# The low halves of the last layer's weights made on VectorE inside the first feed-forward, not on GpSimd behind it

## The chip, the cores and the metric

The kernel runs on all 8 cores of one Trainium2 chip. Each core computes one of the eight batch entries (256 tokens of 256 features) with its own copy of the same program, and the cores exchange nothing. The metric is the device time in microseconds of the slowest core. The three timed runs of the kernel before gave 195.15, 195.33 and 195.89 us; the median is 195.33 us.

## The reference, cut to what matters

```python
def layernorm(x): return (x - mean(x)) / sqrt(var(x) + 1e-5)

x = x + tanh(g_xattn[0]) * cross_attention(layernorm(x), ctx, mask, Wq, bq, Wk, bk, Wv, bv)   # 16 heads of 16
# first feed-forward: each of 8 experts takes its top 64 of 256 tokens
h = silu(x_in @ w_gate.T) * (x_in @ w_up.T)          # inner size 1024
x = x + tanh(g_ffn[0]) * scatter_add(gating * (h @ w_down.T))
x = x + tanh(g_xattn[1]) * causal_attention(layernorm(x), ctx, ctx)      # no projections
# last feed-forward, dense over the experts
shared = swiglu(fx @ w_shared_in) @ w_shared_out
hid    = swiglu(fx @ w1_shared)
routed = sum_e wdense[:, e] * (hid @ w2[e])          # wdense: top 2 of 8 by softmax
x = x + tanh(g_ffn[1]) * (shared + routed)
```

## The kernel before

The program is written by hand, engine by engine: each engine has one block of code that it runs in order, and semaphores order the engines among each other. No scheduler moves anything. It has four stages, one behind the other: cross attention (layer 0), the first feed-forward, causal attention (layer 1) and the last feed-forward.

**The first feed-forward** runs over 8 chunks (`CHUNKS`), two for each pair of experts. For chunk j TensorE (PE) does the gate product, turns the hidden block of the chunk before by transposes, does the up product and then the down product (`gate_or_up`, `turn_hidden`, `go_down`, `scatter`; L999, L1010, L1023, L1030). ScalarE (ACT) applies silu to the gate (L492) and copies the turned block out of PSUM (L501). VectorE (DVE) multiplies with the up product (L695) and, in every second chunk, copies the result of a pair out of PSUM (L701, for the last pair L704). The weights come through a ring in SBUF of 4 slots for gate and up (`gu_s`) and 5 slots for down (`wd_s`), all by one DMA queue that SyncE (SP) issues in order (L306, L309); a slot is loaded again when `up_ps` or `down_ps` says that PE is done with it.

**The last weights.** The last feed-forward multiplies in a rounded 32-bit format, with each weight split in a high part (the weight rounded) and a low part (weight minus high part), and three products for each (`PART_PRODUCTS`). The weights are cut into seven pieces (`PIECES`): four quarters of `w2` (128x1024 elements each), `wsi` and `w1` (128x1024 each) and `wso` (128x512). The raw weights and both parts lie over slots of the ring, since the ring is dead after the first feed-forward. So SP loads `w2` when the first five down chunks are done (L311) and the other three when seven up products are done (L314). Behind its last copy of the feed-forward ACT makes the seven high parts (L513). GpSimd (POOL) then makes the seven low parts (L408): in its queue they stand behind `rstd(2)`, the two small operations that give the reciprocal deviation for the norm of layer 1 (L338, L339), and ahead of `rstd(3)`, the same for the norm of the last feed-forward. PE waits for all seven low parts (`w_lo`) only ahead of the first product of the last feed-forward (L1078).

**From the first feed-forward to causal attention.** DVE adds the scattered result to `xs` (L706), takes the moments (L539, L542), waits for `rstd(2)`, and normalizes in two operations of 128x256 straight into the queries `q32` (L547). Then `parts` splits the queries in three bf16 parts, each half of the heads apart: high part (L254, for the second half L259), rest (L257), middle part (L261), low part (L262). ACT writes further copies of these (L427, L430). When both are done for the first half of the heads, PE turns the queries in 32 transposes (`turn_q`, L783), which DVE and ACT copy out (L556, L446), and attention begins: scores for the maxima (L813), maxima on DVE (L569, L570), and the first negative maxima of four heads into `mparts` (L578). `keep_warm` (L770) are matmuls on zeros that PE runs at each step of the norm.

Of the kernel before, what the change touches and what calls it, by code (L numbers as in the profile page):

```python
# [10 lines left out]
ALU = mybir.AluOpType  # L11
# [7 lines left out]
P = 128  # L19
# [11 lines left out]
NE1 = 8  # L31
# [67 lines left out]
def build_program(nc, x, ctxT, ctx, mask, g_xattn, g_ffn, wq, wk, wv, bq, bk, bv, gate0, gate_up, down,  # L101
                  ws_in, w1s, ws_out, w2, wg1, gbias, out):
    with ExitStack() as keep:
# [3 lines left out]
        def sb(name, shape, dt=F32, where=keep):  # L107
            return where.enter_context(nc.sbuf_tensor(name, shape, dt))
# [25 lines left out]
        rs = [sb(f"rs{i}", [P, 2, TT]) for i in range(4)]  # L134

        q32, rq = sb("q32", [P, NH, TT, W]), sb("rq", [P, NH, TT, W])
        k32, rk = sb("k32", [P, NH, TT, W]), sb("rk", [P, NH, TT, W])
        q_nat = sb("q_nat", [P, NH, TT, ROWS[0]], BF16)
        k_nat = sb("k_nat", [P, NH, TT, ROWS[0]], BF16)
        q_t = sb("q_t", [P, NH, S], BF16)  # L140
        k_t = [sb(f"k_t{i}", [P, NH, S], BF16) for i in range(2)]
        v_aug = [sb(f"v_aug{i}", [P, TT, NH, 2 * W]) for i in range(2)]
# [6 lines left out]
        o_nat = k32[:].rearrange("p h t w -> p (h t w)").rearrange("p (t h w) -> p t h w", t=TT, w=W)
# [32 lines left out]
        wsi_s, w1_s, wso_s = (sb(n, [P, DT, m]) for n, m in (("wsi_s", 2 * H1), ("w1_s", 2 * H1), ("wso_s", D)))
        sb("rest_of_slot_2", [P, 4 * DT * HALF - DT * (4 * H1 + D)])
        wsi_p, w1_p, wso_p = ([sb(f"{n}_{p}", [P, DT, m], F32R) for p in ("hi", "lo")]
                              for n, m in (("wsi", 2 * H1), ("w1", 2 * H1), ("wso", D)))
        sb("rest_of_slot_d0", [P, 4 * DT * HALF + 2 * IT * D - 2 * DT * (4 * H1 + D)])
        xn3_p = [sb(f"xn3_{p}", [P, DT, S], F32R) for p in ("hi", "lo")]
        hid_p = [[sb(f"hid{i}_{p}", [P, 2, S], F32R) for p in ("hi", "lo")] for i in range(2)]
        hid = [sb(f"hid{i}", [P, 2, S]) for i in range(2)]
        w2_s = sb("w2_s", [P, 2, NE1, D])  # L190

        ps = keep.enter_context(nc.psum_tensor("ps", [P, 8, 512], F32))

# [37 lines left out]
        stored = sem("stored")  # L231
        zeros_ok, bias_ok, x2_ok = sem("zeros_ok"), sem("bias_ok"), sem("x2_ok")

        PIECES = [(w2_s[:, k, e:e + 4, :], [q[:, k, e:e + 4, :] for q in w2_p]) for k in range(2) for e in (0, 4)]
        PIECES += [(w[:], [q[:] for q in p]) for w, p in ((wsi_s, wsi_p), (w1_s, w1_p), (wso_s, wso_p))]

        N_CONST_FIRST, N_CONST = 6, 22
# [48 lines left out]
        @block.sync  # L286
        def _(sp):
            sp.dma_start(ctxT_s[:], ctxT).then_inc(loaded["ctxT"], 16)
            sp.dma_start(wk_s[:], wk).then_inc(loaded["wk"], 16)
            sp.dma_start(xs[:], x).then_inc(loaded["x"], 16)  # L290
            sp.dma_start(bk_s[:], bk.partition_broadcast(P)).then_inc(loaded["bk"], 16)
            sp.dma_start(wq_s[:], wq).then_inc(loaded["wq"], 16)
            sp.dma_start(maski[:], mask).then_inc(loaded["mask"], 16)
            for dst, src in ((graw[:, 0:2], g_xattn), (graw[:, 2:4], g_ffn)):
                sp.dma_start(dst, src.partition_broadcast(P)).then_inc(loaded["gains"], 16)
            for dst, src in ((bq_s, bq), (bv_s, bv)):
                sp.dma_start(dst[:], src.partition_broadcast(P)).then_inc(loaded["bias"], 16)
# [5 lines left out]
            for j in range(CHUNKS):  # L303
                if j >= GU_SLOTS:
                    sp.wait_ge(up_ps, j - GU_SLOTS + 1)
                sp.dma_start(gu_s[j % GU_SLOTS][:], gate_up[j]).then_inc(gu_in[j % GU_SLOTS], 16)  # L306
                if j >= WD_SLOTS:
                    sp.wait_ge(down_ps, j - WD_SLOTS + 1)
                sp.dma_start(wd_s[j % WD_SLOTS][:], down[j]).then_inc(wd_in[j % WD_SLOTS], 16)  # L309
            sp.wait_ge(down_ps, WD_SLOTS)  # L310
            sp.dma_start(w2_s[:], w2).then_inc(loaded["w2"], 16)  # L311
            sp.wait_ge(up_ps, CHUNKS - 1)
            for dst, src in ((wsi_s, ws_in), (w1_s, w1s), (wso_s, ws_out)):
                sp.dma_start(dst[:], src).then_inc(loaded["w1"], 16)  # L314
# [7 lines left out]
        def _(pool):  # L322
# [78 lines left out]
                pool.wait_ge(hot_ok, 2 * TT)  # L401
                pool.tensor_tensor(gated[:, t, :, :], onehot[:, t, :, :], bcast(lg[:, t, :], 2, CAP), ALU.mult).then_inc(gated_ok, 1)
            rstd(2, SCALE ** -2)
            for i, (raw, part_of) in enumerate(PIECES):
                pool.wait_ge(w_hi, i + 1)
                if i == 0:
                    pool.wait_ge(up_ps, CHUNKS - 2)
                pool.tensor_tensor(part_of[LO], raw, part_of[HI], ALU.subtract).then_inc(w_lo, 1)  # L408
            rstd(3)


# [1 line left out]
        def _(act):  # L413
# [91 lines left out]
            for i, (raw, part_of) in enumerate(PIECES):  # L505
                if i == 0:
                    act.wait_ge(loaded["w2"], 16)
                    act.wait_ge(up_ps, CHUNKS - 3)
                elif i == 4:
                    act.wait_ge(loaded["w1"], 48)  # L510
                    act.wait_ge(up_ps, CHUNKS)
                    act.wait_ge(down_ps, CHUNKS - 2)
                act.activation(part_of[HI], raw, ACT.Copy).then_inc(w_hi, 1)  # L513
# [21 lines left out]
        def _(dve):  # L535
# [156 lines left out]
            for j in range(CHUNKS):  # L692
# [478 lines left out]
```

## Time and profile before

| | before |
|---|---|
| timed runs, median | 195.33 us |
| profiled execution, span from first to last instruction | 194.4 us (core 2, the slowest; 191.3 to 194.4 over the cores) |
| profiled execution, time of the whole launch | not shown by the page; the median above is 0.93 us over the span |
| busy on core 2: PE, DVE, ACT, POOL | 165.3, 101.1, 63.8, 37.7 us |
| first feed-forward | about 64 to 119 us |
| norm and queries of layer 1 | about 120 to 143 us |
| last feed-forward's products | about 171 to 191 us |

All times of the trace are microseconds from the start of the span, on core 2 where nothing else is said. The chain of waits is the chain of work that ended last: what stands in it sets the end of the program, and time off it costs nothing until it gets onto it.

### The profile page before, as it was taken

How to read it: one execution, taken by the hardware profiler on the slowest of the kernel's cores; microseconds unless marked ns; L12 is line 12 of the kernel's file. 1: busy time of each engine (PE TensorE's matmuls, PEld its weight loads, DVE VectorE, ACT ScalarE, POOL GpSimd, SP SyncE). 2: the span in 40 equal slices, each digit the busy share in tenths (PEclk: the TensorE clock that was granted, in tenths of full speed). 3: DMA queues.
4: the chain of work that ended last, by engine and by line, in shares of the span. 5: the costliest groups of instructions: out<-in, count | busy, mean ns of one | idle time of the engine just before them, and what ended most of it. 6: DMA issues, size and time to landing. Idle time of an engine off the chain costs nothing.

```text
span 194.4 us, 2878 instructions; the slowest of 8 cores (191.3 to 194.4 us)
## 1 busy us (share of the span) xinstructions
PE 165.3 (85%) x1127; PEld 99.1 (51%) x1127; DVE 101.1 (52%) x247; ACT 63.8 (33%) x102; POOL 37.7 (19%) x57
## 2 busy tenths in 40 slices
PE   6787799997698999999999997533399998899993
PEld 2566646652474344444534454100377864399883
DVE  0459898736498021011210212799949746455654
ACT  2045726671470042220222049411053561243000
POOL 2189940001000400000000000799500000100000
PEclk9979789999979999999999999965559999998888
DMA  5699999999300089999999993000000000000000
GB/s 129 161 241 308 351 330 356 330 325 334 142 3 0 2 236 283 295 330 364 300 351 319 339 340 145 0 0 0 0 0 2 3 0 3 0 0 3 0 27 27
DMA packets 5341, 31.01 MB, mean 159 GB/s; under 512 B 1360, under 2 KB 2000, under 8 KB 3152
## 3 DMA queue, kind: packets, MB, share of 16 engines
q1 hardware_dynamic: 5328, 30.83, 49.1%
q8 instruction: 9, 0.15, 0.3%
q14 instruction: 4, 0.03, 0.1%
HBM read 30.56 MB, written 0.26 MB: 159 GB/s over the span
## 4 chain that ended last, share of the span: by engine, by line
PE 61%; DVE 25%; DMA 4%; POOL 3%; ACT 2%; issue 2%; SPq 1%; POOLq 0%; DVEq 0%; ACTq 0%
PE ps L999 14%; PE ps L1078 10%; PE ps L1023 7%; DMA maski<-in_mask 4%; PE ps L858 3%; PE ps L840 3%; PE ps L783 3%; PE ps L842 3%; DVE q L547 2%; PE ps L1010 2%; PE ps L770 2%; PE ps L1030 2%; DVE q_nat L254 2%; PE ps L976 2%; DVE mx L567 2%
## 5 line engine op out<-in xcount | busy, mean ns | idle before, releaser
L770 PE MATMUL ps<-zerosb 128*128 128x512 bf16 x87 | 27.6, 429 | 11.5 <-DVE q L547 4.0
L999 PE MATMUL ps<-gu_s,k_t 128*64 128x512 f32 x128 | 30.5, 600 | 0.0
L457 ACT ACTIVATE probs<-ps 128x512 f32<-128x512 f32 (+1 forms) x32 | 17.3, 544 | 18.6 <-PE ps L844 10.1
L695 DVE TENSOR_TENSOR probs<-probs,ps 128x512 f32<-128x512 f32 x8 | 5.5, 688 | 34.2 <-PE ps L999 32.7
L338 POOL TENSOR_SCALAR rs<-mv 128x2 f32<-128x2 f32 x4 | 0.8, 193 | 110.0 <-DVE mv L542 110.0
L770 PEld LDWEIGHTS ps<-zerosb 128*128 128x128 bf16 x87 | 8.0, 106 | 24.0 <-DVE q L547 4.5
L840 PE MATMUL ps<-q_t,k_t 99*128 99x256 bf16 (+1 forms) x64 | 15.8, 260 | 0.1
L492 ACT ACTIVATE probs<-ps 128x512 f32<-128x512 f32 x8 | 4.8, 598 | 32.0 <-PE ps L999 32.0
L1023 PE MATMUL ps<-wd_s,probs 128*64 128x256 f32 x128 | 15.2, 381 | 0.0
L842 PE MATMUL ps<-mT,head_row 128*128 128x256 bf16 x64 | 15.0, 260 | 0.0
L999 PEld LDWEIGHTS ps<-gu_s,k_t 128*64 128x64 f32 x128 | 8.3, 136 | 12.4 <-issue 11.7
L1023 PEld LDWEIGHTS ps<-wd_s,probs 128*64 128x64 f32 x128 | 8.9, 137 | 6.7 <-issue 3.1
L783 PE MATMUL ps<-identb,q_nat 128*99 128x128 bf16 (+1 forms) x64 | 6.3, 283 | 7.0 <-DVE q_nat L262 4.7
L408 POOL TENSOR_TENSOR w_lo<-w_s,w_hi 128x1024 fp32r<-128x1024 f32 x5 | 11.8, 2378 | 0.0
L567 DVE TENSOR_REDUCE mx<-ps 128x2 f32<-128x512 f32 x16 | 10.6, 686 | 1.5 <-PE ps L810 1.3
L783 PEld LDWEIGHTS ps<-identb,q_nat 128*99 128x99 bf16 (+1 forms) x64 | 5.8, 176 | 8.4 <-issue 5.6
L756 DVE SCALAR_TENSOR_TENSOR xn<-ps,wd,xn 128x256 f32<-128x256 f32 x14 | 6.8, 484 | 3.2 <-PE ps L1078 2.8
L858 PE MATMUL ps<-probs,v_aug 128*32 128x256 f32 (+1 forms) x128 | 7.7, 358 | 0.4 <-ACT probs L457 0.3
L840 PEld LDWEIGHTS ps<-q_t,k_t 99*128 99x128 bf16 (+1 forms) x64 | 6.2, 97 | 3.2 <-ACT probs L457 1.8
L813 PE MATMUL ps<-k_t,q_t 96*128 96x128 bf16 (+1 forms) x32 | 6.9, 270 | 0.1
L1078 PE MATMUL ps<-w_hi,hid_hi 128*128 128x512 f32 x16 | 6.9, 433 | 0.0
L1078 PE MATMUL ps<-w_hi,hid_lo 128*128 128x512 f32 x16 | 6.9, 433 | 0.0
(207 smaller groups left out, 309.3 us busy)
## 6 DMA issues: line engine op xcount, KB each, us to landing
gu_s<-in_gate_up SPq DMA_DIRECT2D x8, 2048.0 KB, 17.7
wd_s<-in_down SPq DMA_DIRECT2D x8, 1024.0 KB, 18.4
w_s<-in_w SPq DMA_DIRECT2D x1, 2048.0 KB, 13.3
wsi_s<-in_ws_in SPq DMA_DIRECT2D x1, 512.0 KB, 9.4
w_s<-in_w1s SPq DMA_DIRECT2D x1, 512.0 KB, 10.1
ctxT_s<-in_ctxT SPq DMA_DIRECT2D x1, 256.0 KB, 3.1
wk_s<-in_wk SPq DMA_DIRECT2D x1, 256.0 KB, 3.4
xs<-in_x SPq DMA_DIRECT2D x1, 256.0 KB, 4.7
```

The lines of the kernel that those rows point to most:

```text
L408: pool.tensor_tensor(part_of[LO], raw, part_of[HI], ALU.subtract).then_inc(w_lo, 1)
L457: act.activation(probs[g % 2][:, h, 0:width], bank(SCORE_K[h % 2])[:, 0:width], ACT.Exp).then_inc(a["p_ok"], 1)
L567: dve.tensor_reduce(mx[:, :, n], b.rearrange("p (t k) -> p t k", t=TT), AX, ALU.max).then_inc(a["mx_ok"], 1)
L770: pe.matmul(bank(b).rearrange("p (a b) -> p a b", a=4), zerosb[:], bcast(zerosb[:], 1, 4), start=True, stop=True, skip_group_check=True)
L783: last = pe.transpose(bank16(b)[0:rows, hh * S + t * P:hh * S + (t + 1) * P], nat[:, GH * g + hh, t, 0:rows], identb[:])
L813: pe.matmul(b[:, t * P:t * P + (t + 1) * P], q, kt[0:rows, n, 0:(t + 1) * P], start=True, stop=False, skip_group_check=True)
L840: pe.matmul(to, kt[0:rows, n, t * P:(t + 1) * P], q_t[0:rows, n, lo:S], start=True, stop=False, skip_group_check=True)
L842: last = pe.matmul(to, head_row[:, h, :], mT[:, g, lo:S], start=False, stop=layer == 0, skip_group_check=True)
L858: last = pe.matmul(bank(VALUES[g % 2])[32 * hh:32 * hh + 32, lo:S], v_aug[layer][:, t, GH * g + hh, :], probs[g % 2][:, hh, t * S:t * S + ...
L999: last = pe.matmul(bank(banks[j % 2])[64 * e:64 * e + 64, :], xin[:, d, 2 * pair + e, :], gu_s[j % GU_SLOTS][:, w, e, d, :], start=(d == 0 ...
L1023: last = pe.matmul(bank(DOWN)[64 * e:64 * e + 64, 0:D], hT_s[:, j % 2, i, 64 * e:64 * e + 64], wd_s[j % WD_SLOTS][:, e, i, :], start=(c == ...
L1078: last = pe.matmul(dst, stationary(a, k), moving(b, k), start=(k == 0 and i == 0), stop=(k == inner - 1 and i == len(PART_PRODUCTS) - 1))
```

## The change

The low parts are made on DVE, in the chunks 5, 6 and 7 of the first feed-forward, two, two and three pieces behind what DVE does for the chunk anyway. The high parts move on ACT to behind the copies of chunks 4, 5 and 6. For this the raw weights must be in SBUF earlier and can't lie in the ring: three quarters of `w2` get tiles of their own, and the rest is loaded over tiles of layer 0 that are dead by then (`v_aug[0]`, `k32` and `rk` as `k_pair`, `k_nat` as `k_flat`, `ctxT_s`). SP issues these loads, and the down chunk of the fifth ring slot, ahead of the gate and up load of chunk 4 and not at the end. The parts still lie over ring slots, of chunks whose products are done. The space comes from a smaller DMA scratch (`dynamic_dma_scratch_size`). GpSimd keeps only `rstd`.

```diff
+SPLIT_AT = {5: (0, 1), 6: (2, 3), 7: (4, 5, 6)}
...
+        w2_s = [sb(f"w2_s{i}", [P, 4, D]) for i in range(3)]
+        w2_s.append(v_aug[0][:].rearrange("p t h w -> p (t h w)").rearrange("p (e d) -> p e d", e=4))
+        wsi_s = k_pair[:].rearrange("p i h t w -> p (i h t w)").rearrange("p (d m) -> p d m", d=DT)
+        w1_s = k_flat[:, 0:DT * 2 * H1].rearrange("p (d m) -> p d m", d=DT)
+        wso_s = ctxT_s
...
+            for j in range(GU_SLOTS):
+                load_gate_up(j)
+                load_down(j)
+            load_down(GU_SLOTS)
+            for i in range(3):
+                load_w2(i)
+            sp.wait_ge(A[0]["pv_ps"], NG)
+            load_w2(3)
+            sp.wait_ge(A[0]["x_ok"], len(OUT_PARTS))
+            sp.wait_ge(A[1]["kt_ps"], NG)
+            for dst, src in ((wsi_s, ws_in), (w1_s, w1s), (wso_s, ws_out)):
+                sp.dma_start(dst[:], src).then_inc(loaded["w1"], 16)
+            for j in range(GU_SLOTS, CHUNKS):
+                sp.wait_ge(up_ps, j - GU_SLOTS + 1)
+                load_gate_up(j)
                 if j >= WD_SLOTS:
                     sp.wait_ge(down_ps, j - WD_SLOTS + 1)
-            sp.wait_ge(down_ps, WD_SLOTS)
-            sp.dma_start(w2_s[:], w2).then_inc(loaded["w2"], 16)
-            sp.wait_ge(up_ps, CHUNKS - 1)
-            for dst, src in ((wsi_s, ws_in), (w1_s, w1s), (wso_s, ws_out)):
-                sp.dma_start(dst[:], src).then_inc(loaded["w1"], 16)
+                    load_down(j)
...
             rstd(2, SCALE ** -2)
-            for i, (raw, part_of) in enumerate(PIECES):
-                pool.wait_ge(w_hi, i + 1)
-                if i == 0:
-                    pool.wait_ge(up_ps, CHUNKS - 2)
-                pool.tensor_tensor(part_of[LO], raw, part_of[HI], ALU.subtract).then_inc(w_lo, 1)
             rstd(3)
...
                 act.activation(hT_s[:, j % 2, :, :], bank(HT[j % 2]).rearrange("p (i s) -> p i s", i=IT), ACT.Copy).then_inc(hT_ok, 1)
+                for i in SPLIT_AT.get(j + 1, ()):
+                    raw, part_of = PIECES[i]
+                    if i < 4:
+                        act.wait_ge(loaded["w2"], 64)
+                        act.wait_ge(up_ps, 5)
+                    else:
+                        act.wait_ge(loaded["w1"], 48)
+                        act.wait_ge(up_ps, 7)
+                        act.wait_ge(down_ps, 4)
+                    act.activation(part_of[HI], raw, ACT.Copy).then_inc(w_hi, 1)
...
                     dve.tensor_copy(y_s[:, pair % 2, :], bank(DOWN)[:, 0:D]).then_inc(y_ok, 1)
+                for i in SPLIT_AT.get(j, ()):
+                    raw, part_of = PIECES[i]
+                    dve.wait_ge(w_hi, i + 1)
+                    dve.wait_ge(up_ps, 6 if i < 4 else 7)
+                    dve.tensor_tensor(part_of[LO], raw, part_of[HI], ALU.subtract).then_inc(w_lo, 1)
...
-    nc = bacc.Bacc("TRN2", target_bir_lowering=False, num_devices=1)
+    nc = bacc.Bacc("TRN2", target_bir_lowering=False, num_devices=1, dynamic_dma_scratch_size=1024)
```

DVE in the last chunks of the first feed-forward, before. `probs` holds the hidden block here, and `wq_s` the result of a pair of experts; the rows go from chunk 5 to the addition to `xs`:

```order
L695 TENSOR_TENSOR probs<-probs,ps 128x512 [waits up_ps,silu_ok] x2
L701 COPY wq_s<-ps 128x256 [waits scat_ps,down_ps]
L695 TENSOR_TENSOR probs<-probs,ps 128x512 [waits up_ps,silu_ok]
L704 COPY wq_s<-ps 128x256 [waits scat_ps,down_ps]
L706 TENSOR_TENSOR xs<-xs,ps 128x512 [waits scat_ps]
```

The same place now (L695 is L712 here, L701 and L704 are L718 and L726; L723 is the new subtraction):

```order
L712 TENSOR_TENSOR probs<-probs,ps 128x512 [waits up_ps,silu_ok]
L723 TENSOR_TENSOR w_lo<-w_s,w_hi 128x1024 [waits up_ps,w_hi] x2
L712 TENSOR_TENSOR probs<-probs,ps 128x512 [waits up_ps,silu_ok]
L718 COPY wq_s<-ps 128x256 [waits scat_ps,down_ps]
L723 TENSOR_TENSOR w_lo<-w_s,w_hi 128x1024 [waits up_ps,w_hi]
L723 TENSOR_TENSOR w_lo<-v_aug,w_hi 128x1024 [waits up_ps,w_hi]
L712 TENSOR_TENSOR probs<-probs,ps 128x512 [waits up_ps,silu_ok]
L723 TENSOR_TENSOR wsi_lo<-k_pair,wsi_hi 128x1024 [waits up_ps,w_hi]
L723 TENSOR_TENSOR w_lo<-k_flat,w_hi 128x1024 [waits up_ps,w_hi]
L723 TENSOR_TENSOR wso_lo<-ctxT_s,wso_hi 128x512 [waits up_ps,w_hi]
L726 COPY wq_s<-ps 128x256 [waits scat_ps,down_ps]
```

Seven subtractions moved in between the multiplications and copies of chunks 5, 6 and 7; the last three stand ahead of the copy of the last pair.

SP's queue behind the loads of chunk 3, before (`gu_s` is gate and up, `wd_s` down; the first two rows are the loads of chunk 6):

```order
L306 DMA gu_s<-in_gate_up 128x4096 [waits up_ps]
L309 DMA wd_s<-in_down 128x2048 [waits down_ps]
L306 DMA gu_s<-in_gate_up 128x4096 [waits up_ps]
L309 DMA wd_s<-in_down 128x2048 [waits down_ps]
L311 DMA w_s<-in_w 128x4096 [waits down_ps]
L314 DMA wsi_s<-in_ws_in 128x1024 [waits up_ps]
L314 DMA w_s<-in_w1s 128x1024
L314 DMA wso_s<-in_ws_out 128x512
```

And now, from the down load of chunk 3 to that of chunk 5:

```order
L314 DMA wd_s<-in_down 128x2048 x2
L317 DMA w_s<-in_w 128x1024 x3
L317 DMA v_aug<-in_w 128x1024 [waits pv_ps_0]
L330 DMA k_pair<-in_ws_in 128x1024 [waits kt_ps_1,x_ok_0]
L330 DMA k_flat<-in_w1s 128x1024
L330 DMA ctxT_s<-in_ws_out 128x512
L311 DMA gu_s<-in_gate_up 128x4096 [waits up_ps] x2
L314 DMA wd_s<-in_down 128x2048 [waits down_ps]
```

The loads of the last weights moved from the end of the queue to ahead of the gate and up load of chunk 4, two of them behind waits on layer 0 and on the turning of layer 1's keys.

## Rows read from the trace of the kernel before

**Rows 1.** Cores: span, mean granted TensorE clock.

```profile
core 0: 193.6 us, clock 0.929
...
core 2: 194.4 us, clock 0.913
```

**Rows 2.** Chain of waits in order of time: start us, us, what.

```profile
123.56 4.78 DVE q L547 x2
128.36 2.33 DVE q_nat L254
130.72 2.44 DVE rq L257
...
137.90 1.37 DVE q_nat L262
139.41 3.62 PE ps L783 x32
...
146.28 0.18 DVE mparts L578
```

**Rows 3.** Timeline of POOL, 123 to 139 us: start us, us, operation.

```profile
123.49 9.39 POOL L408 TENSOR_TENSOR w_lo<-w_s,w_hi 128x1024 fp32r<-128x1024 f32 x4
...
137.68 1.30 POOL L408 TENSOR_TENSOR wso_lo<-wso_s,wso_hi 128x512 fp32r<-128x512 f32 x1
```

**Rows 4.** Timeline of DVE, second half of the heads, from 139 us.

```profile
139.19 0.41 DVE L257 TENSOR_TENSOR rq<-q,q_nat 128x256 f32<-128x256 f32 x1
139.63 0.30 DVE L261 CAST q_nat<-rq 128x256 bf16<-128x256 f32 x1
139.97 0.43 DVE L262 TENSOR_TENSOR q_nat<-rq,q_nat 128x256 bf16<-128x256 f32 x1
```

**Rows 5.** DVE by line and form: busy us, mean ns of one, idle before.

```profile
L547 DVE TENSOR_SCALAR xn<-xs,mv,rs 128x256 f32<-128x256 f32 x6 | 2.2, 408 | 2.2 <-POOL rs L339 2.2
...
L748 DVE TENSOR_TENSOR hid_lo<-hid,hid_hi 128x512 fp32r<-128x512 f32 x2 | 1.4, 693 | 1.4 <-ACT hid_hi L531 1.4
```

**Rows 6.** Timeline of DVE, chunks 5 to 7, 101 to 119 us.

```profile
101.07 0.69 DVE L695 TENSOR_TENSOR probs<-probs,ps 128x512 f32<-128x512 f32 x1 [3.82 <-PE ps L999]
...
108.17 0.69 DVE L695 TENSOR_TENSOR probs<-probs,ps 128x512 f32<-128x512 f32 x1 [6.42 <-PE ps L999]
...
109.83 0.42 DVE L701 COPY wq_s<-ps 128x256 f32<-128x256 f32 x1 [0.97 <-PE ps L1023]
...
114.07 0.69 DVE L695 TENSOR_TENSOR probs<-probs,ps 128x512 f32<-128x512 f32 x1 [3.82 <-PE ps L999]
...
119.12 0.42 DVE L704 COPY wq_s<-ps 128x256 f32<-128x256 f32 x1 [4.36 <-PE ps L1023]
```

**Rows 7.** Timeline of ACT, 99 to 121 us.

```profile
99.12 0.60 ACT L501 ACTIVATE probs<-ps 128x512 f32<-128x512 f32 x1
...
112.12 0.60 ACT L501 ACTIVATE probs<-ps 128x512 f32<-128x512 f32 x1
...
115.51 0.60 ACT L501 ACTIVATE probs<-ps 128x512 f32<-128x512 f32 x1 [2.79 <-PE ps L1010]
...
117.53 3.88 ACT L513 ACTIVATE w_hi<-w_s 128x1024 fp32r<-128x1024 f32 x4
```

**Rows 8.** Timeline, keys of layer 1 on PE, load of chunk 4 on SP.

```profile
52.66 3.44 PE L783 MATMUL ps<-identb,k_nat 128*96 128x128 bf16 x32
...
67.59 0.33 SPq L306 DMA_DIRECT2D gu_s<-in_gate_up  x1
```

**Rows 9.** Windows: PE, PEld, DVE, ACT, POOL busy us, PEclk, DMA share, GB/s.

```profile
22.00:25.00 3.00, 3.00 (x23) 2.09 (x21) 2.36 (x5) 2.85 (x3) 2.85 (x4) 0.52 1.04 369
122.00:127.00 5.00, 1.98 (x8) 0.42 (x6) 3.90 (x5) 1.82 (x3) 4.36 (x4) 1.00 0.00 0
139.40:145.00 5.60, 5.59 (x46) 5.07 (x47) 2.77 (x8) 3.27 (x4) 0.00 (x0) 0.50 0.00 0
171.40:190.70 19.30, 19.30 (x104) 17.16 (x105) 12.21 (x36) 3.95 (x6) 0.00 (x0) 0.87 0.02 8
```

More of the change, by code:

```diff
@@ L136, in build_program @@
         q32, rq = sb("q32", [P, NH, TT, W]), sb("rq", [P, NH, TT, W])
-        k32, rk = sb("k32", [P, NH, TT, W]), sb("rk", [P, NH, TT, W])
+        k_pair = sb("k_pair", [P, 2, NH, TT, W])
+        k32, rk = k_pair[:, 0], k_pair[:, 1]
         q_nat = sb("q_nat", [P, NH, TT, ROWS[0]], BF16)
-        k_nat = sb("k_nat", [P, NH, TT, ROWS[0]], BF16)
+        k_flat = sb("k_flat", [P, NH * TT * ROWS[0] // 2])
+        k_nat = k_flat[:].bitcast(BF16).rearrange("p (h t r) -> p h t r", h=NH, t=TT)
         q_t = sb("q_t", [P, NH, S], BF16)
@@ L148, in build_program @@
         rden = sb("rden", [P, TT, NH])
[L149 removed]
+        o_nat = k32.rearrange("p h t w -> p (h t w)").rearrange("p (t h w) -> p t h w", t=TT, w=W)
         tokens = xs[:].rearrange("p t (h w) -> p t h w", w=W)
@@ L181, in build_program @@
         w2_p = [sb(f"w2_{p}", [P, 2, NE1, D], F32R) for p in ("hi", "lo")]
[L182 to L186, printed above, removed]
+        wsi_p, w1_p = ([sb(f"{n}_{p}", [P, DT, 2 * H1], F32R) for p in ("hi", "lo")] for n in ("wsi", "w1"))
         xn3_p = [sb(f"xn3_{p}", [P, DT, S], F32R) for p in ("hi", "lo")]
@@ L189, in build_program @@
         hid = [sb(f"hid{i}", [P, 2, S]) for i in range(2)]
-        w2_s = sb("w2_s", [P, 2, NE1, D])
+        sb("rest_of_slots_3_d0_d1", [P, 4 * DT * HALF + 4 * IT * D - 8 * DT * S])
+        sb("rest_of_slot_d2", [P, 2 * IT * D])
+        wso_p = [sb(f"wso_{p}", [P, DT, D], F32R) for p in ("hi", "lo")]
         ps = keep.enter_context(nc.psum_tensor("ps", [P, 8, 512], F32))
@@ L232, in build_program @@
         zeros_ok, bias_ok, x2_ok = sem("zeros_ok"), sem("bias_ok"), sem("x2_ok")
-        PIECES = [(w2_s[:, k, e:e + 4, :], [q[:, k, e:e + 4, :] for q in w2_p]) for k in range(2) for e in (0, 4)]
+        PIECES = [(w2_s[i][:], [q[:, i // 2, i % 2 * 4:i % 2 * 4 + 4, :] for q in w2_p]) for i in range(4)]
         PIECES += [(w[:], [q[:] for q in p]) for w, p in ((wsi_s, wsi_p), (w1_s, w1_p), (wso_s, wso_p))]
@@ L302, in _, with load_gate_up, load_down, load_w2 @@
             sp.dma_start(gb1[:], gbias.partition_broadcast(P)).then_inc(loaded["gate1"], 16)
-            for j in range(CHUNKS):
-                if j >= GU_SLOTS:
-                    sp.wait_ge(up_ps, j - GU_SLOTS + 1)
+            def load_gate_up(j):
                 sp.dma_start(gu_s[j % GU_SLOTS][:], gate_up[j]).then_inc(gu_in[j % GU_SLOTS], 16)
+            def load_down(j):
+                sp.dma_start(wd_s[j % WD_SLOTS][:], down[j]).then_inc(wd_in[j % WD_SLOTS], 16)
+            def load_w2(i):
+                sp.dma_start(w2_s[i][:], w2[:, i // 2, i % 2 * 4:i % 2 * 4 + 4, :]).then_inc(loaded["w2"], 16)
+            for j in range(GU_SLOTS):
[13 more added lines that the diff above has]
+                load_gate_up(j)
                 if j >= WD_SLOTS:
                     sp.wait_ge(down_ps, j - WD_SLOTS + 1)
-                sp.dma_start(wd_s[j % WD_SLOTS][:], down[j]).then_inc(wd_in[j % WD_SLOTS], 16)
-            sp.wait_ge(down_ps, WD_SLOTS)
-            sp.dma_start(w2_s[:], w2).then_inc(loaded["w2"], 16)
-            sp.wait_ge(up_ps, CHUNKS - 1)
-            for dst, src in ((wsi_s, ws_in), (w1_s, w1s), (wso_s, ws_out)):
-                sp.dma_start(dst[:], src).then_inc(loaded["w1"], 16)
+                    load_down(j)
             for t in range(TT):
@@ L501, in _ @@
                 act.activation(hT_s[:, j % 2, :, :], bank(HT[j % 2]).rearrange("p (i s) -> p i s", i=IT), ACT.Copy).then_inc(hT_ok, 1)
-            table(ACT.Exp, 1)
[L505 to L513, printed above, removed]
+                for i in SPLIT_AT.get(j + 1, ()):
[8 more added lines that the diff above has]
+                    act.activation(part_of[HI], raw, ACT.Copy).then_inc(w_hi, 1)
+            table(ACT.Exp, 1)
             act.wait_ge(A[1]["q32_ok"], TT)
```

## The prediction

> **What bounds the kernel now.** I read the cores first: core 2 is the slowest at 194.4 us, core 0 stands at 193.6 [rows 1], so all of them have to get faster for the time to fall. Then the chain of waits, in order of time. Between the first feed-forward and causal attention it is DVE's alone for 15.8 us: from 123.56, when the reciprocal deviation is there, to 139.41, when PE starts to turn the queries. There the reader sees operations on tiles of 128x256 that take 2.3 to 2.4 us each: two norms in 4.78, then four operations of `parts` of which the first two are shown, then the fifth at 1.37 [rows 2].
>
> The same operations have other prices elsewhere. Right behind 139.19 the second half of the heads goes through `parts` in 0.41, 0.30 and 0.43 us [rows 4]; a norm operation of the same size is 408 ns where the mean of six is taken [rows 5]. So DVE is slowed about six times, and only for a stretch. The timeline of POOL gives the stretch: its low parts begin at 123.49, seven of them back to back, and the last ends at 138.98 [rows 3]. The first DVE operation that begins after that has the short price. ACT and PE have next to nothing to do there. I take it that DVE's operations wait for POOL's, one for one, and that this holds the chain.
>
> **What the change removes.** All seven POOL operations leave this stretch; POOL keeps the two small ones of `rstd` that end before 123.56. The first half's chain, priced by rows without POOL beside them: two norms at 0.41 (0.82), high part 0.30 (as L261, the same form), rest 0.41, high part of the second half 0.30, middle part 0.30, low part 0.43. That is 2.56 us. Between the rows of [rows 4] lie 0.03 and 0.04 us, so five gaps add 0.2: 2.76 us. It ends at 126.32 and not at 139.27 (137.90 + 1.37), and PE follows 0.14 behind as now [rows 2]. **Saved: 12.95 us.** What is late next: ACT's copies need the rest (at about 125.2) and 0.43 to 0.65 us each, so they are done near 125.7, ahead of DVE. The warming matmuls on PE take 0.8 us at each of the last three steps, at most until 126.1. The second half of the heads needs 1.2 us more of DVE, until 127.5, as it did before in the shade of the transposes. The unknowns are small here: the floor of the chain is 2.5, and a ceiling of 3.5 if the casts of strided tiles cost half as much again, so 12.2 to 13.2.
>
> **The clock.** From 139.40 to 145.00 TensorE was granted 0.50, the 1.2 GHz level, and it was busy 5.59 of 5.60 us; before it the engine had stood nearly idle behind DVE [rows 9]. From the start of the transposes (139.41) to the first `mparts` (146.28) it took 6.87 us [rows 2]. In 122 to 127, where PE has the warming matmuls, the grant is still 1.00 [rows 9]. With the wait gone PE comes to the transposes at the full level. Upper bound: the 3.62 us of transposes halve (1.81), and some 0.3 us of the first scores: 2.1. Lower bound: nothing, since in layer 0, in the same pattern of short work and turning, 22 to 25 us were granted 0.52 [rows 9]. The transposes will begin at full level and part of the stretch may lose it. I take 1.3 us, a bit over half, because the start of the transposes is surely in the good part.
>
> **What the change adds on DVE.** The low parts cost DVE 693 ns for 128x512 with the same operands and output type [rows 5] against 0.41 for 256 columns [rows 4], so 0.28 per 256 columns: 1.25 us for 1024. Three gaps take them [rows 6]. Chunk 5: DVE is free at 101.76 and two pieces end at 104.3; the next multiplication is due at 108.17. Chunk 6: free after the pair's copy at 110.25, two pieces end at 112.75; due 114.07. Chunk 7: free at 114.76, 1.25 + 1.25 + 0.69 end at 117.95; due for the last copy at 119.12. Spare 3.9, 1.3 and 1.2 us: **cost nothing**, hidden by PE's products. What is queued behind each piece is the next multiplication, for which PE's `turn_hidden` waits, and for chunk 7 the last pair's copy, which is on the chain. Bound from above: at POOL's 2.35 us a piece (9.39 for four, [rows 3]) the last copy would come at about 121.6, 2.5 late. Bound from below: nothing.
>
> **On ACT** the high parts take 0.97 each [rows 7]. Behind the copy of chunk 4 (99.12 + 0.60) two end at 101.7, and DVE has its first at 100.7, before it is free. The last three begin at 112.72 and end at 115.3 to 115.6; the next thing in ACT's queue is the copy that now begins at 115.51. At worst 0.1 late, and PE has eight down products before it needs that copy: nothing. The 5.7 us of high parts that ACT did behind 117.53 were not on the chain.
>
> **On SP and the DMA queue** the last weights come 36 us and more earlier. SP's queue now waits on the turned keys (52.66 + 3.44 = 56.10) before it gets to chunk 4, whose own wait ends at 67.59 [rows 8]: 11.5 us spare. The added early loads are 4.25 MB, behind the chunks 0 to 3 in the same queue, and the late loads are gone, so no chunk comes later. Nothing.
>
> **The sum.** 194.4 - 12.95 - 1.3 + 0 = 180.15 us of span; the median of the timed runs lies 0.93 over the profiled span, and I keep that: **181.1 us**. The rest of the program moves as a block.
>
> **Rivals.**
>
> *The clock falls during the transposes all the same.* Then the stretch from the transposes to `mparts` costs 6.87 again, the clock term is 0, and the time is 182.4. For it: the 22 to 25 window. Against it: 122 to 127 at 1.00 with less PE work than the new stretch has. Beside this stands a rule of the Trainium skill, TensorE: Matmul & The Clock Gate, Part 4: PE-mode transpose: transposes don't count as busy for the clock the way matmuls do. By that rule this rival is what happens on most cores; the trace agrees as far as the transposes after 139.4 ran at 0.50 throughout.
>
> *The clock of the last stage.* The products of 171.40 to 190.70 had a mean grant of 0.87 on core 2 [rows 9], 19.30 us for what would be 16.8 at the full level. This is neither of the two levels, and it came late in the stage. If it hits a core like core 0 as well, which had 193.6 [rows 1] and now would stand at 179.35 + 0.93 = 180.3, it adds 2.5: 182.8; from the first product on at 0.81 (my estimate of its level, since 0.87 is a mean with full grant at the start) 3.9: 184.2. The Trainium skill, same page, section Seeing it yourself, says that with three cores of a die in dense matmuls a limiter takes the whole die to 13/16. If it spares all cores, core 0 is the slowest and 180.3 the time.
>
> *The subtractions are slower than their row.* At 2.35 us each, 183.6, as worked out above.
>
> *DVE's slowness in 123 to 139 is not POOL's doing*, but comes with the queries' tiles or this place. Then the chain keeps its 15.8 us and the time is 195.3. Against it stands the jump from 2.4 to 0.41 for L257 on the same tiles, at the end of POOL's last operation [rows 2, 3, 4].
>
> *Slower than before: what slows DVE is a second operand from SBUF beside any busy engine, ACT too.* Then the subtractions are slow where they now stand. The three gaps hold 6.4 + 3.8 + 4.4 = 14.6 us and the pieces count 6.5 full ones, so at t us each the feed-forward grows by 6.5 t - 14.6. The gain of 14.25 is eaten at t = 4.4 us. At six times their row, 7.5 us, the kernel takes about 34 us more than forecast: 215. Against it: the 693 ns row has two SBUF operands, and ACT was at work in 117.53 to 121.4 while DVE's copy at 119.12 took its usual 0.42 [rows 6, 7]; nothing in the trace speaks for it but the size of the slowdown.
>
> **How the numbers follow.** My forecast, with 179.7 to 182.0 around it for the chain's bounds and half of the clock's: 0.60. Clock falls in the transposes: 0.17. Limiter on the slowest core: 0.12, half of it under 183.4. Slower subtractions: 0.06, half under 183.4. Not POOL: 0.03. Slower by two SBUF operands: 0.02. The range of 179.7 to 183.4 holds 0.86 of that by my count; I don't make it narrower since the clock is decided anew on each core. A measurement of this kernel can tell about 0.5% from no change. Faster by over 0.5%: 0.95; within: 0.03; slower: 0.02.
>
> **What would show it.** In the profile after: no POOL operation of this kind anywhere. The norms and `parts` of layer 1 at 0.3 to 0.43 us, and some 2.9 us from the end of `rstd(2)` to the first transpose. Seven subtractions on DVE of 1.25 us (the last 0.69) between 101 and 118 us, and the last pair's copy still at 119.1, with PE at its present pace from 64 to 119. The grant at 1.00 when the transposes begin; from there to `mparts` 5 to 6 us. It is wrong if DVE's operations stay above 1 us there, if the copy at 119.1 comes later, or if a chunk's load is waited for.

## The result, and the profile after

The changed kernel takes 180.53 us, median of four runs (180.51, 180.52, 180.53 and 183.0), against 195.25 us for the kernel before on the same chip: a ratio of 0.9239, 95% interval 0.9192 to 0.9286. The forecast was 181.1 us in a range of 179.7 to 183.4. The ratio, and below the medians and ranges too, leave out runs in which the cores of one die had a lower clock and took over 1% longer than those of the other, here those of 183.0 and 180.53.

The profiled execution took 180.52 us, 1.72 over its slowest core's span of 178.8 us. The slowest core is now core 1; core 2, the slowest before [rows 1], is among the fastest at 176.3 us:

```profile
core 1: 178.8 us, clock 0.964
```

The chain of waits from the last pair's copy to the first maxima parts, to be laid beside [rows 2] (start us, us, what; L564 was L547, L261 was L254, L264 was L257, L805 was L783):

```profile
118.91 0.43 DVE wq_s L726
...
120.56 0.70 DVE xs L728
...
123.34 0.75 DVE q L564 x2
124.11 0.31 DVE q_nat L261
124.44 0.43 DVE rq L264
...
125.89 1.06 PE ps L805 x16
...
130.76 0.18 DVE mparts L595
```

From the norm, right behind `rstd(2)`, to the first transpose it is 2.55 us (125.89 - 123.34), where it was 15.85. The chain gives two ACT copies as the last link, but the second of them is for the other half of the heads, and PE's first transpose doesn't wait for it. It waits for the low part, which ended at 125.74, 0.15 ahead of PE as before. PE's own warming matmuls ended at 125.74 too; they don't hold the start, since without them it comes 2.54 us behind the norm (`keep_warm` taken out, below). DVE's timeline:

```profile
123.34 0.73 DVE L564 TENSOR_SCALAR q<-xs,mv,rs 128x256 f32<-128x256 f32 x2 [1.10 <-POOL rs L361]
...
125.31 0.43 DVE L269 TENSOR_TENSOR q_nat<-rq,q_nat 128x256 bf16<-128x256 f32 x1
```

In the three chunks DVE's timeline now reads so, beside [rows 6]. The subtractions take 1.22 us each, and in an unbroken row start 1.13 apart:

```profile
101.45 2.35 DVE L723 TENSOR_TENSOR w_lo<-w_s,w_hi 128x1024 fp32r<-128x1024 f32 x2
...
111.09 1.22 DVE L723 TENSOR_TENSOR w_lo<-v_aug,w_hi 128x1024 fp32r<-128x1024 f32 x1
...
113.86 0.69 DVE L712 TENSOR_TENSOR probs<-probs,ps 128x512 f32<-128x512 f32 x1 [1.55 <-PE ps L1021]
...
116.73 0.68 DVE L723 TENSOR_TENSOR wso_lo<-ctxT_s,wso_hi 128x512 fp32r<-128x512 f32 x1
...
118.91 0.42 DVE L726 COPY wq_s<-ps 128x256 f32<-128x256 f32 x1 [1.49 <-PE ps L1045]
```

The multiplications and the copy come 0.21 us sooner than on core 2 before, all of them by the same amount: another core with another start, and no delay by the subtractions. Before the copy DVE still stood idle for 1.49 us. The windows, beside [rows 9]; the first is the stretch from the first transpose to `mparts`, the second the products of the last feed-forward:

```profile
125.89:130.76 4.87, 4.53 (x56) 3.43 (x56) 3.80 (x12) 3.27 (x4) 0.00 (x0) 1.00 0.00 0
155.86:175.05 19.19, 19.19 (x104) 17.05 (x105) 12.20 (x36) 3.95 (x6) 0.00 (x0) 0.88 0.02 8
```

The sum against the profiled spans: 13.30 us in the chain, 2.0 us from the first transpose to `mparts` (6.87 to 4.87), 0.21 from the start of the slowest core and 0.11 in the last products make 15.6, which is 194.4 - 178.8. The slowest core is another one than before, so the last two terms are differences between cores and not the change's. The medians fell by 14.7 only, since the profiled execution of the kernel before was one of its slower ones (see the 0.93 us below).

### The profile page after: what moved, and what is told of

Its sections match the earlier page's. It is cut to its first block, busy times and chain, and to the rows that moved or that the text cites. A ratio compares the mean times of both kernels' runs of the same rounds, so it can differ in the third digit from the quotient of the medians.

```text
span 178.8 us, 2893 instructions; the slowest of 8 cores (175.5 to 178.8 us)
## 1 busy us (share of the span) xinstructions
PE 158.3 (89%) x1127; PEld 94.1 (53%) x1127; DVE 95.1 (53%) x254; ACT 64.0 (36%) x102; POOL 22.2 (12%) x50
## 4 chain that ended last, share of the span: by engine, by line
PE 64%; DVE 20%; DMA 5%; ACT 3%; issue 2%; SPq 2%; POOL 2%; POOLq 0%; DVEq 0%; ACTq 0%
PE ps L1021 15%; PE ps L1100 11%; PE ps L1045 8%; DMA bv_s<-in_bv 5%; PE ps L880 4%; PE ps L862 3%; PE ps L864 3%; PE ps L1032 3%; PE ps L1052 2%; PE ps L805 2%; PE ps L792 2%; PE ps L998 2%; DVE mx L584 2%; DVE top L688 2%; PE ps L832 2%
## 5 line engine op out<-in xcount | busy, mean ns | idle before, releaser
L792 PE MATMUL ps<-zerosb 128*128 128x512 bf16 x87 | 25.8, 408 | 4.2 <-DVE zerosb L634 1.0
L712 DVE TENSOR_TENSOR probs<-probs,ps 128x512 f32<-128x512 f32 x8 | 5.5, 688 | 29.6 <-PE ps L1021 28.1
L805 PE MATMUL ps<-identb,q_nat 128*99 128x128 bf16 (+1 forms) x64 | 4.8, 235 | 4.1 <-ACT q_nat L444 2.7
L805 PEld LDWEIGHTS ps<-identb,q_nat 128*99 128x99 bf16 (+1 forms) x64 | 4.3, 136 | 5.2 <-ACT q_nat L444 3.7
L1100 PE MATMUL ps<-w_lo,hid_hi 128*128 128x512 f32 x16 | 6.9, 430 | 0.0
L832 PE MATMUL ps<-k_t,q_t 99*128 99x256 bf16 x32 | 6.7, 302 | 0.0
```

Of the source, the lines that this page charges most:

```text
L792: pe.matmul(bank(b).rearrange("p (a b) -> p a b", a=4), zerosb[:], bcast(zerosb[:], 1, 4), start=True, stop=True, skip_group_check=True)
L805: last = pe.transpose(bank16(b)[0:rows, hh * S + t * P:hh * S + (t + 1) * P], nat[:, GH * g + hh, t, 0:rows], identb[:])
L832: last = pe.matmul(b[:, t * S:(t + 1) * S], q, kt[0:rows, n, :], start=True, stop=True)
L1100: last = pe.matmul(dst, stationary(a, k), moving(b, k), start=(k == 0 and i == 0), stop=(k == inner - 1 and i == len(PART_PRODUCTS) - 1))
```

## The experiments

Theory A, that GpSimd's seven operations beside the norm and the query parts were the wait, worth 13.3 us, and that the clock gives 2.0 on top, was tried against others. Ratios are to the kernel before on the same chip.

**The changed kernel again.** No edit. 

> The changed kernel once more, for comparison on the same chip as the others: 180.5 by every theory, and up to 183 in an execution in which the last stage has a lower clock on more cores.

Measured: 179.86 us (178.78 to 180.06), ratio 0.920 (0.914 to 0.926). It is the base for the next three.

**The low parts on GpSimd behind `rstd(2)` again**, with the early loads, the tiles and ScalarE's part as changed:

```diff
             rstd(2, SCALE ** -2)
+            for i, (raw, part_of) in enumerate(PIECES):
+                pool.wait_ge(w_hi, i + 1)
+                pool.wait_ge(up_ps, 6 if i < 4 else 7)
+                pool.tensor_tensor(part_of[LO], raw, part_of[HI], ALU.subtract).then_inc(w_lo, 1)
...
-                for i in SPLIT_AT.get(j, ()):
-                    raw, part_of = PIECES[i]
-                    dve.wait_ge(w_hi, i + 1)
-                    dve.wait_ge(up_ps, 6 if i < 4 else 7)
-                    dve.tensor_tensor(part_of[LO], raw, part_of[HI], ALU.subtract).then_inc(w_lo, 1)
```

VectorE also waits for the low parts ahead of its first output of layer 1, which writes over a raw tile. 

> The changed kernel with the low parts back on GpSimd behind rstd(2), as before; the early loads, the tiles they lie in and the high parts in the feed-forward stay as changed. Theory A: all of the gain is the stretch behind rstd(2), so it is lost and the time is that of the kernel before, 195.3 (194.5 to 196). Rival C (a part of the gain is from the earlier loads or the high parts on ScalarE): under 194.5 by that part.

Measured: 194.54 us, ratio 0.9961 (0.9925 to 0.9998). All of the gain is gone but 0.8 us (0.0 to 1.5); the chain has its old durations:

```profile
123.05 4.77 DVE q L568 x2
127.84 2.33 DVE q_nat L261
...
138.89 3.62 PE ps L806 x32
```

From the norm to the first transpose it is 15.84 us again. So the loads, the dead tiles and ScalarE's part bring at most 1.5 us by themselves. Whether the 0.4% is theirs these runs don't show.

**The low parts on GpSimd inside the feed-forward.** The same loop, but ahead of `rstd(2)`. 

> The changed kernel, but the seven low parts are made by GpSimd in the first feed-forward (its loop stands ahead of rstd(2) and waits for the same high parts and ring slots), not by VectorE. Theory A (only the place in time matters: GpSimd's operations must not stand beside the norm and the query parts): GpSimd starts each piece when its high part is there, 2.4 us each, 1.3 for the last, so the last one ends near 119.5, before rstd(2) at 122.3; VectorE's multiplications in the chunks read one operand from PSUM and keep 0.69 us; time 180.5 as the changed kernel. Rival B (the engine matters: GpSimd slows whatever VectorE does beside it): the multiplications and copies of chunks 5 to 7 are stretched to up to 2.4 us each, 1 to 4 us later at the end of the feed-forward, 182 to 185.

Measured: 179.44 us (179.03 to 180.12), ratio 0.9193 (0.9139 to 0.9247): the same as the changed kernel within the intervals. GpSimd took twice as long for each piece as VectorE, and it didn't matter; its timeline, and VectorE's:

```profile
107.84 2.37 POOL L428 TENSOR_TENSOR w_lo<-w_s,w_hi 128x1024 fp32r<-128x1024 f32 x1 [2.06 <-ACT w_hi L532]
...
118.41 1.28 POOL L428 TENSOR_TENSOR wso_lo<-ctxT_s,wso_hi 128x512 fp32r<-128x512 f32 x1
```

```profile
109.82 0.42 DVE L722 COPY wq_s<-ps 128x256 f32<-128x256 f32 x1 [0.97 <-PE ps L1044]
...
119.12 0.42 DVE L725 COPY wq_s<-ps 128x256 f32<-128x256 f32 x1 [4.36 <-PE ps L1044]
```

The copy at 109.82 and that at 119.12 ran while GpSimd was in a subtraction, and took 0.42: operations of VectorE that read PSUM, with at most one input in SBUF, don't meet it. Theory A stands, rival B falls for this place. The last low part ends at 119.69, ahead of `rstd(2)`. What counts here is when the low parts are made, not by which engine.

**The low parts on GpSimd behind the query parts**, in the kernel before:

```diff
             rstd(2, SCALE ** -2)
+            pool.wait_ge(A[1]["q_lo"], 2)
             for i, (raw, part_of) in enumerate(PIECES):
```

> The kernel before with one line more: GpSimd waits for the low part of the queries' second half ahead of its seven subtractions, so they run beside causal attention, from about 127 to 143 us, and not beside the norm and the query parts. Loads, high parts and everything else as before. Theory A: the stretch from rstd(2) to the turning of the queries is 2.6 us as in the changed kernel and TensorE keeps its full clock there; in attention VectorE's maxima read PSUM and are not slowed, only its few copies into SBUF could be; 180.5 to 182.5. Rival B (GpSimd slows whatever VectorE does beside it): some 28 maxima beside 16.4 us of GpSimd go to 2 us each or wait for it, the gain moves into attention and is lost: 190 to 195.

Measured: 187.97 us (187.11 to 188.64), ratio 0.961 (0.955 to 0.968). Half of the gain, between both ranges; neither theory had it. What A said of the norm holds: on core 0 the first transpose comes 2.54 us behind it (126.32 - 123.78). The maxima, too, kept their 0.29 and 0.41 us. But DVE's timeline shows two of its smallest operations, of 8 columns, slowed, and later free:

```profile
130.74 0.41 DVE L571 TENSOR_REDUCE mx<-ps 128x1 f32<-128x256 f32 x1
131.19 0.87 DVE L579 TENSOR_SCALAR mparts<-mx 128x8 bf16<-128x8 f32 x1
132.09 2.26 DVE L580 SCALAR_TENSOR_TENSOR mparts<-mx,mparts 128x8 bf16<-128x8 f32 x1
...
138.47 0.50 DVE L579 TENSOR_SCALAR mparts<-mx 128x8 bf16<-128x8 f32 x1
139.00 2.26 DVE L580 SCALAR_TENSOR_TENSOR mparts<-mx,mparts 128x8 bf16<-128x8 f32 x1
...
146.01 0.17 DVE L580 SCALAR_TENSOR_TENSOR mparts<-mx,mparts 128x8 bf16<-128x8 f32 x1
```

GpSimd was in subtractions from 127.38 to 142.46. Free of it each of them takes 0.17. They lost 0.70 + 2.09 and 0.33 + 2.09, 5.2 us in all, and all of attention waits for `mparts`. TensorE idled meanwhile (2.97 us ahead of 134.41) and its grant went to 0.50:

```profile
132.00:136.00 4.00, 1.59 (x10) 1.04 (x11) 3.60 (x7) 0.00 (x0) 4.00 (x3) 0.72 0.00 0
136.00:140.00 4.00, 4.00 (x29) 3.18 (x27) 2.83 (x7) 0.98 (x2) 4.00 (x3) 0.50 0.01 2
```

To the changed kernel 8.1 us are missing. The other 2.9 fall where the grant was at or near 0.50, until about 147 us; they weren't measured apart.

So a VectorE operation waits until the GpSimd operation that runs is over, and its own size doesn't matter: of 8 columns it can lose as much (2.09 us) as of 256.

**Two low parts left behind `rstd(2)`.**

```diff
                 for i in SPLIT_AT.get(j, ()):
+                    if i > 4:
+                        continue
...
             rstd(2, SCALE ** -2)
+            for i, (raw, part_of) in list(enumerate(PIECES))[5:]:
+                pool.wait_ge(w_hi, i + 1)
+                pool.tensor_tensor(part_of[LO], raw, part_of[HI], ALU.subtract).then_inc(w_lo, 1)
```

> The changed kernel with the last two low parts (w1 and wso, 2.4 and 1.3 us on GpSimd) back on GpSimd behind rstd(2), the other five on VectorE in the feed-forward. Theory A (VectorE's operation waits until the GpSimd operation that is running is over, one for one): the two norms end with GpSimd's two, near 127.0 and not 124.1, so 2.9 us are lost, and the clock holds: 182.7 to 183.5. Rival G (the two share bandwidth, each at half pace): about 0.8 us lost, 180.5 to 181. Rival H (any GpSimd work there costs the whole stretch): 190 or more.

Measured: 184.96 us (184.72 to 185.16), ratio 0.9455 (0.9427 to 0.9482), above theory A's range and far from both rivals'. The wait is as theory A has it; the timelines of GpSimd and of VectorE on core 0:

```profile
123.06 2.42 POOL L428 TENSOR_TENSOR w_lo<-k_flat,w_hi 128x1024 fp32r<-128x1024 f32 x1
125.43 1.31 POOL L428 TENSOR_TENSOR wso_lo<-ctxT_s,wso_hi 128x512 fp32r<-128x512 f32 x1
```

```profile
123.13 3.77 DVE L567 TENSOR_SCALAR q<-xs,mv,rs 128x256 f32<-128x256 f32 x2 [1.10 <-POOL rs L361]
126.93 0.29 DVE L261 CAST q_nat<-q 128x256 bf16<-128x256 f32 x1
```

The two norms ended where GpSimd's two operations ended (126.9 against 126.7) and lost 3.0 us; the cast behind them is at its free price at once. What I had wrong is the clock. TensorE idled for 2.98 us ahead of 126.95, the transposes to `mparts` then took 6.1 us (128.70 to 134.83) with a grant of 0.74 and not 4.87, 1.3 us more. 3.0 + 1.3 on 180.5 gives 184.8. The grant did not fall in the transposes. On core 0 it was 0.50 just ahead of them, and on core 2 they began at 0.50 and ran into 1.00 (windows, and the transposes, of core 2):

```profile
128.00:129.00 1.00, 1.00 (x6) 0.58 (x5) 0.75 (x3) 0.43 (x1) 0.00 (x0) 0.50 0.00 0
129.00:130.00 1.00, 1.00 (x18) 1.00 (x17) 0.40 (x1) 0.00 (x0) 0.00 (x0) 0.85 0.00 0
130.00:131.00 1.00, 1.00 (x21) 0.99 (x19) 0.28 (x1) 0.95 (x2) 0.00 (x0) 1.00 0.00 0
```

```profile
128.62 2.28 PE L810 MATMUL ps<-identb,q_nat 128*96 128x128 bf16 x32
```

There the warming matmuls ahead of the transposes were the slow ones. On all eight cores the lower grant cost 0.6 to 1.3 us.

**Memsets in place of subtractions.** Seven memsets of a dead ring slot (128x2048) on GpSimd behind `rstd(2)` of the changed kernel:

```diff
             rstd(2, SCALE ** -2)
+            pool.wait_ge(down_ps, CHUNKS)
+            for i in range(7):
+                chain.then(pool.memset(idle_tile[:], 0.0))
```

> The changed kernel with seven memsets of 128x2048 elements on GpSimd behind rstd(2), into a ring slot that is dead by then (they compute nothing). They write SBUF and read nothing, some 2.4 us each by the 0.58 us of the 128x480 ones at the start. Theory A as I put it (VectorE's operations wait for GpSimd's, one for one, whatever these are): the stretch is as slow as in the kernel before, eight operations of about 2.4 us or until the memsets end, 193 to 196. Rival I (it takes a GpSimd operation that reads: VectorE operations with two inputs in SBUF meet it in reading): all eight keep 0.3 to 0.4 us, 180.5. Rival J (the kind of VectorE's operation decides): casts and the norms wait for a memset each, the TENSOR_TENSOR ones (L264, L269) keep 0.42, so five of the first seven are slow: 10 to 12 us lost, 190 to 193.

Measured: 189.06 us (188.56 to 190.35), ratio 0.9707 (0.9639 to 0.9775). A memset took 1.88 us and not 2.4, so the cost is less than rival J's sum, but the pattern is rival J's: casts and norms slow, subtractions not. The timeline of GpSimd and of VectorE on core 7:

```profile
124.81 13.14 POOL L428 MEMSET rest_of_slot_d<- 128x2048 f32 x7
```

```profile
124.91 3.75 DVE L567 TENSOR_SCALAR q<-xs,mv,rs 128x256 f32<-128x256 f32 x2 [1.10 <-POOL rs L361]
128.69 1.86 DVE L261 CAST q_nat<-q 128x256 bf16<-128x256 f32 x1
130.58 0.42 DVE L264 TENSOR_TENSOR rq<-q,q_nat 128x256 f32<-128x256 f32 x1
130.92 1.51 DVE L266 CAST q_nat<-q 128x256 bf16<-128x256 f32 x1
...
134.36 0.43 DVE L269 TENSOR_TENSOR q_nat<-rq,q_nat 128x256 bf16<-128x256 f32 x1
```

Norms and casts waited for a memset each; subtractions with two inputs in SBUF ran beside one at 0.42 and 0.43. From the norm to the first transpose it is 10.03 us and not 2.55, and behind it the clock is at 0.50. A copy out of PSUM beside a memset (L576, at 136.59) kept its 0.68. Beside GpSimd's subtractions, which read, they had taken 2.44 [rows 2]. So "whatever these are" in my theory was too wide: it depends on both operations. The Trainium skill, SBUF — State Buffer, section Who interferes with whom, says the same: casts and scalar operations in a mode of two ports meet any GpSimd operation, a two-input one only a GpSimd operation that reads. The runs agree with it in every row shown here, the 8-column ones included.

**The clock alone, from before.** More warming matmuls while VectorE is slow:

```diff
-            for ready, n in ((x2_ok, 1), (mv_ok[2], TT), (rs_ok[2], 1), (A[1]["q32_ok"], TT), (A[1]["q_r"], 1)):
+            for ready, n, warm in ((x2_ok, 1, WARM), (mv_ok[2], TT, WARM), (rs_ok[2], 1, 20), (A[1]["q32_ok"], TT, 20), (A[1]["q_r"], 1, 25)):
                 pe.wait_ge(ready, n)
-                keep_warm(WARM, GATE[0])
+                keep_warm(warm, GATE[0])
```

> The kernel before with more warming matmuls on TensorE in the stretch behind rstd(2): 20, 20 and 25 instead of 3, 3 and 3, so that it is busy while VectorE is slow; the wait itself stays. It prices the clock alone. Theory A (the wait is worth 13.3 us of the gain, the clock 2.0): TensorE keeps the full level from 123 to 145, the time from the first transpose to the first mparts goes from 6.9 to 4.9 us, and the kernel takes 193.3 (193 to 194). Rival D (the clock is a bigger part, or it also costs elsewhere in the stage): under 192.5. Rival E (the clock is worth nothing since VectorE and ScalarE set the pace behind the transposes): 195.3.

Measured: 194.41 us (193.17 to 194.65) against 195.69 on this chip, ratio 0.992 (0.9885 to 0.9955), a gain of 0.9 to 2.3 us. The median lies 0.4 above theory A's range, but the gain holds its 2.0 and excludes both rivals, as E needs no gain and D one of more than 2.8. The chain shows the wait unchanged and the stretch behind it short, 4.88 us from the first transpose to `mparts`:

```profile
122.92 4.79 DVE q L547 x2
...
138.81 1.06 PE ps L783 x16
...
143.69 0.18 DVE mparts L578
```

It is 4.87 or 4.88 us on all eight cores here, and 6.44 to 7.09 in the kernel before.

**The clock alone, from after.** The five groups of warming matmuls taken out:

```diff
             for ready, n in ((x2_ok, 1), (mv_ok[2], TT), (rs_ok[2], 1), (A[1]["q32_ok"], TT), (A[1]["q_r"], 1)):
                 pe.wait_ge(ready, n)
-                keep_warm(WARM, GATE[0])
```

> The changed kernel without the five groups of warming matmuls between the first feed-forward and the turning of the queries. TensorE then has nothing to do for 5.3 us. Theory A: the wait is still gone; the clock falls on some cores in the transposes or behind, and the time is between 180.0 (it holds) and 182.0 (it falls as in the kernel before, 2.0 us). Rival D (the clock is the bigger part of the gain): 184 or more.

Measured: 181.99 us (181.65 to 182.42), ratio 0.9305 (0.9276 to 0.9333). Against the changed kernel's 0.920 and 0.924 that is 1.3 to 2.1 us more, at theory A's upper end. On core 7 the transposes took 3.62 us again, and `mparts` came 7.1 us behind their start, at 132.49; ahead of them TensorE had idled for 5.37 us:

```profile
125.39 3.62 PE L805 MATMUL ps<-identb,q_nat 128*96 128x128 bf16 x32 [5.37 <-ACT q_nat L444]
```

**All seven in chunk 7.**

```diff
-                for i in SPLIT_AT.get(j, ()):
+                for i in (range(len(PIECES)) if j == CHUNKS - 1 else ()):
                     raw, part_of = PIECES[i]
                     dve.wait_ge(w_hi, i + 1)
```

> The changed kernel with all seven subtractions on VectorE in chunk 7, behind its multiplication (the high parts on ScalarE stay where they are). Theory A: seven pieces take 7.5 us from 114.5 and end at 122.0; the copy of the last pair, queued behind them, was due at 118.9, so it is 3.1 us late and everything behind it: 183.0 to 183.6. Rival F (that copy isn't what sets the end, or the pieces slow each other less): 180 to 181. The clock may fall on top, another 0 to 2.

Measured: 185.59 us (183.69 to 186.03), ratio 0.9505 (0.9471 to 0.9539). The copy of the last pair came right behind the subtractions, on core 6:

```profile
114.79 0.69 DVE L712 TENSOR_TENSOR probs<-probs,ps 128x512 f32<-128x512 f32 x1 [3.82 <-PE ps L1021]
...
122.81 0.41 DVE L726 COPY wq_s<-ps 128x256 f32<-128x256 f32 x1
125.40 0.69 DVE L728 TENSOR_TENSOR xs<-xs,ps 128x512 f32<-128x512 f32 x1 [2.17 <-PE ps L1052]
```

```profile
123.28 2.08 PE L1052 MATMUL ps<-wq_s,k_t 128*128 128x256 f32 x4 [3.49 <-DVE wq_s L726]
```

It lies 8.0 us behind the multiplication and not 5.05, so the delay of 3.0 us is as worked out, and rival F falls. TensorE's clock comes on top: from the copy to the addition (L728) it takes 2.59 us on core 6 and 1.65 in the changed kernel, since the matmuls of L1052 in between, behind 3.49 us of idling, take 2.08 us and not 1.13. On other cores, core 1 for one, these keep their time and the warming matmuls are slow: `mparts` comes 9.4 us behind the start of L361 where it is 8.15 in the changed kernel. On cores 4 and 5 neither was. 3.0 and the 0.9 or 1.3 on 180.5 give 184.4 to 184.8. The profiled execution took 183.69 and the median is 185.59; that last 0.8 us is not accounted for, since no slower execution was profiled.

No version of these beats the changed kernel clearly; the one with GpSimd inside the feed-forward is its equal.

## Why the prediction was right, and where it was off

- **The wait was GpSimd's** and its removal was priced well: 12.95 forecast, 13.30 measured. Most of the 0.35 between them is that an operation that waits for nothing begins before the one ahead of it has ended: the cast L266 takes 0.2 us from start to start, and I had given it 0.34.
- **The subtractions in the feed-forward are free**: 1.25 us each forecast, 1.22 measured and 1.13 from start to start; the copy at the end was not late, with 1.49 us spare for the 1.2 forecast. That there is an end to this is shown by all seven in chunk 7.
- **ScalarE and the loads** cost nothing, as forecast: its high parts end at 114.92 on core 1, ahead of the copy at 115.29, and the multiplications and copies of DVE kept their distances. The high parts that ACT did behind 117.53 before took 6.3 us, until 123.82, and not 5.7 as the prediction has it; they were off the chain either way.
- **The clock term was mis-sized**: 1.3 us taken, 2.0 measured, near the upper bound of 2.1. The step that failed is "part of the stretch may lose it": the grant stayed at 1.00 on all eight cores from 122 to 131 us. The bound of 2.1 was made up wrongly, too: the transposes went from 3.62 to 2.19 us, 1.43 and not 1.81, and scores and maxima gave the other 0.57. On the other cores of the kernel before, the stretch took 6.44 to 7.09 us, so the term is 1.6 to 2.2 us by core. The rival from the Trainium skill (TensorE: Matmul & The Clock Gate, Part 4), that the clock falls during transposes since these don't count as busy, did not happen here. Nor did it in any other run: on no core of the ten other profiles did the grant fall within these 32 transposes. Where they ran at 0.50 it was 0.50 ahead of them already, in the kernel before (139.41) since some time between 126 and 130 us, and on several cores it rose within them. Ahead of the falls shown here TensorE had idled. So the 0.50 of [rows 9], which the prediction counted for that rival, came with the wait.
- **The 0.93 us around the span was wrong.** I took the difference of the median and a profiled span of another execution. Wherever a run lists both its time and its cores, the time is 1.7 us above the slowest core (1.70 to 1.73 in the four of the changed kernel). By that the profiled execution of the kernel before took 196.1, above its median and each of its timed runs there. The two misses have opposite signs, 1.35 us of span too much in the sum and 0.8 too little around it, and the forecast came out 0.6 high. That they partly cancel is luck.
- **The clock of the last stage** did come as that rival has it, on the slowest core and on core 0, which the prediction gave 0.12. Cores 0 and 1 had a mean grant of 0.88 in the last products and 0.81 from 164 us on; cores 2 and 3 of the same die stayed at 1.00. It costs less than I worked out from the mean grant: the products take 19.19 us on core 1 and 17.52 on core 2, 1.7 us and not 2.5. Core 0 still ended at 178.2, since it was at its norms 1.25 us sooner than before (122.88 and 124.13) and its clock term is 2.2. So this clock is one source of the spread. The other is when a core comes to the norms of layer 1, 121.71 to 123.34 over the eight cores: in the profile of the changed kernel again, the slowest core (178.0 us) had 1.00 in its last products, but started the norms at 124.19, 0.9 us or more behind the others. What sets that start no run here shows.

## What to carry to other kernels

When VectorE's operations in a stretch all last as long as GpSimd's, compare their kinds and not their sizes. Here a cast or a norm waited for GpSimd's subtractions and for its memsets, an operation with two SBUF inputs only for the subtractions, which read, and one that reads PSUM with at most one SBUF input for neither. Put bulk work of GpSimd where VectorE reads PSUM, and don't overlook small operations, which lose as much as large ones. And when a wait of a few microseconds comes off ahead of matmuls, count the clock with it: here it added 2.0 to 13.3.

## What the runs showed of the hardware

- Of the kinds named above, a VectorE operation waits until the running GpSimd operation is over, and behind back-to-back ones loses a whole one: 2.26 us for 8 columns beside operations of 2.35, 1.86 us for a cast beside memsets of 1.88.
- After 2.9 to 3.0 us of idling the grant was at 0.50 ahead of the transposes on all eight cores, at a cost of 0.6 to 1.3 us; with five groups of three matmuls ahead of the same transposes and no wait it stayed at 1.00. In no profile did it fall within the 32 transposes, 2.19 us at the full level and 3.62 at 0.50.
- In the last products two cores of a die ran at 0.81 and the two others at 1.00 (cores 0 and 1 against 2 and 3 in the changed kernel, the reverse in the kernel before), for some 1.7 us on 17.52.
- An engine can stand in issuing a load. In the changed kernel SP had issued 13 MB for the first feed-forward from about 9 us on, then needed 10.95 and 3.34 us for the second and third of three loads of 512 KB; the loads of the same size at 43.75 and 55.98 took 0.33 each:

```profile
14.80 10.95 SPq L317 DMA_DIRECT2D w_s<-in_w  x1
...
25.80 3.34 SPq L317 DMA_DIRECT2D w_s<-in_w  x1
...
43.75 0.33 SPq L317 DMA_DIRECT2D v_aug<-in_w  x1
```

In the kernel before, SP issued 12 MB there with no issue over 1.35 us. Whether the loads under way or the smaller `dynamic_dma_scratch_size` is the cause these runs don't separate. It cost nothing here, since SP's next load waits until 43.75 anyway; an engine with work of its own behind such loads would have stood still.
